# Top-32 steps of a four-layer attention and expert kernel: one element a quad moved from the causal attention stage to the third attention stage

## Chip, core and metric

The kernel runs on one core of one Trainium2 chip. The metric is the time of one execution on the device, in microseconds (us), with all inputs in the chip's memory at the start. Shorter is better.

## What is computed

The input x holds 32 elements of 128 tokens by 128 channels; a context holds 32 elements of 77 keys. Four layers follow, each an attention to the context and then a feed-forward part, all in float32 as the reference has them:

- Layer 0: 16-head attention of the normalised x to the context; then a block of its own with causal 16-head self-attention and a mixture of 8 experts (2 a token, all computed).
- Layer 1: attention to the context with ReLU on the projections; then a shared MLP and 16 routed experts with a capacity.
- Layer 2: attention to the context; then a linear layer with quantised input.
- Layer 3: 8-head attention to the context in which only the 32 keys count that rank highest in a given tensor `attention_weight` (32 x 8 x 128 x 77), and a linear layer.

Only the last layer uses that ranking, but it depends on nothing but its input, so it can be worked out at any time before layer 3:

```
rank = argsort(argsort(-attention_weight))
top_mask = rank < 32
probs = softmax(q k) * top_mask;  probs = probs / (sum(probs) + 1e-5)
```

## The kernel before

**Stages.** The program is one sequence of stages on five engines (TensorE, VectorE, ScalarE, GpSimd, and SyncE for transfers), which wait for each other by semaphores. In order they are L0x (attention to the context, layer 0), L0s (causal self-attention), L0m (experts of layer 0), L1x (attention to the context of layer 1, the third attention stage), L1a and L1b (routing and experts of layer 1), L2x (attention), L2n and L2f (quantised layer), L3 (masked attention). A stage works on 8 quads of 4 elements each. Nothing schedules the work at run time: the order on each engine is the order in which the code writes it.

**One attention stage (L0x, L0s, L1x, L2x).** All four share the same code. `tiled` writes TensorE's part, `tiled_body` has a VectorE and a ScalarE version. The unit of work is one element of a quad. For unit u, TensorE's `body` computes the first half of the scores of the next unit, `scores(nxt, 0)` (L1725 for the causal mask, L1728), transposes the maxima of this one (L1736), computes its scores again with keys on the partitions and the maxima subtracted (L1747, L1750), then the second half, `scores(nxt, 1)`, and then the values of the unit before, `values` (L1764). At fixed units the projections of the next quad come between: transposes L1557, queries L1699, keys L1704, values L1709, and the output of the quad before, L1715.

**VectorE's part in a unit**, as `body` of `tiled_body` writes it, is in this order:

1. `half_maxima(nxt, 0)`: the row maxima of 8 of the 16 heads, out of PSUM (L1091). TensorE's second half of the scores goes to the same PSUM banks and waits for it.
2. At unit 0 the normalisation statistics of the quad after next (L961, L967); in L0s also at unit 2. At unit 3 (not in L0s) `end_sum` (L1126 in L1x).
3. `take(picks, n)`: two steps of the top-32 search, if the stage has one.
4. `half_maxima(nxt, 1)`, then `pad` (L1100, L1102). TensorE's transposes of the maxima wait for these.
5. At unit 2 `end_begin` (L1117 in L0s, L1120 elsewhere), at unit 3 `values` (L1083 or L1085).
6. `take(picks, n)` again: two more steps.
7. `divide` of the unit before (L1107, L1111), which needs that unit's values from TensorE.

**The top-32 search.** `top_keys(n, slot, room)` handles element n: 8 tiles of 128 tokens by 77 keys. Four rounds each find the 8 largest numbers of a row (MAX8, L1341) and overwrite them (MATCH_VALUE_LOAD and MATCH_REPLACE8, L1339), in 16 steps of four tiles each; a last step turns what was overwritten into the mask (L1346), stored in `arena2`. Two MAX8 steps and two replacing steps make one round, so with two steps in each of the two `take` calls a unit does one round, and a quad does one element. The numbers of element n are loaded by SyncE (`load_aw`) into a ring of two slots and one spare; before the load of element n it waits until element n-2 is finished. There are two rings: RING_EARLY in `arena2`, and RING_LATE in `arena0`, which holds the experts' weights of layer 0 until L0m ends.

**Where the 32 elements are done before the change.** One a quad in L0s (0 to 7), two a quad in L0m (8 to 23, between expert steps), both with RING_EARLY; the last eight (24 to 31) in L1b, with RING_LATE.

**SyncE's order.** It issues the loads of elements 0 to 9, waits for L0x to end and loads two biases of layer 2, loads elements 10 to 23, waits for L0m to end, loads 24 and 25, then the shared and the first routed experts' weights of layer 1, and then waits for what L1a produces.

Of the kernel before, what the change touches and what calls it, by code (L numbers as in the profile page):

```python
# [83 lines left out]
def wait_apart(e, wait, passed):  # L84

    e.wait_ge(*wait)
    e.sem_inc(passed, 1)


def program(nc, a, out):  # L90
    ctx = ExitStack()
    with ctx:
# [9 lines left out]
        def every(n, **other):  # L102
# [55 lines left out]
        RING_EARLY, RING_LATE = (room.rearrange("q (s t k) -> q s t k", s=3, t=8)  # L158
                                 for room in (arena2[:].bitcast(F32)[:, 24 * 4 * SC:24 * 4 * SC + RING], arena0[:, 0:RING]))
# [18 lines left out]
        def weights_of(i):  # L178

            room = wlate[:, i * WE:(i + 1) * WE]  # L180
            return room[:, 0:F1], room[:, F1:2 * F1], room[0:FC, 2 * F1:].rearrange("p (k c) -> p k c", k=2)
# [171 lines left out]
        def _(sp):  # L353
            def load(dst, src):
                sp.dma_start(dst, src).then_inc(loaded, 16)  # L355
                N_LOADS[0] += 1
# [47 lines left out]
            def load_aw(n, room):  # L404
                if n > 1:
                    sp.wait_ge(top_step, (n - 1) * TOP_STEPS + 1)
                sp.dma_start(room[:, n % 2, :, :], a["aw"][n]).then_inc(aw_loaded[n % 2], 16)
# [3 lines left out]
            sp.wait_ge(*quad_done.at("L0s", 0, 0))  # L411
            load(bvo[:, 0, 0, :], a["bv2"].partition_broadcast(128))
            load(bvo[:, 0, 1, :], a["bo2"].partition_broadcast(128))
            for n in range(10, 24):
                load_aw(n, RING_EARLY)

            def load_gate_up(e):
                g_, u_, _ = weights_of(e % 2)
                if e > 1:
                    sp.wait_ge(*h_ps.at("L1b", 0, 2 * (e - 2) + 2))  # L420
                sp.dma_start(g_, a["w_gate"][e]).then_inc(wgu_loaded[e % 2], 16)
                sp.dma_start(u_, a["w_up"][e]).then_inc(wgu_loaded[e % 2], 16)

            def load_down(e):
                if e > 1:
                    sp.wait_ge(*y_ps.at("L1b", 0, 2 * (e - 2) + 2))
                sp.dma_start(weights_of(e % 2)[2], a["w_down"][e].rearrange("(k f) c -> f k c", k=2)).then_inc(wd_loaded[e % 2], 16)
# [8 lines left out]
                sp.dma_start(of_experts[e * CAP:(e + 1) * CAP, :].rearrange("(n p) c -> p n c", p=128), ye[e % 2]).then_inc(ye_stored[e % 2], 16)  # L436

            sp.wait_ge(*quad_done.at("L1x", 0, 0))
            for n in range(24, 26):
                load_aw(n, RING_LATE)  # L440
            g_, u_, d_ = weights_of(2)
            sp.dma_start(g_, a["sw_gate"]).then_inc(shared_loaded, 16)
# [2 lines left out]
            for e in range(2):  # L445
                load_gate_up(e)
                load_down(e)
            for sem in scattered:
                sp.wait_ge(sem, 16 * 8 * QUADS // 2)
            sp.wait_ge(*quad_done.at("L1b", 0, 0))  # L450
# [506 lines left out]
        def _(dve):  # L957
# [110 lines left out]
            def tiled_body(p):  # L1068
# [4 lines left out]
                def stats(g, k):  # L1073
                    rows = r if k else x
                    if k:
                        dve.wait_ge(*ln.normed.at(p, g, 1))
                    ln_stats(p, g, k, lambda u: rows[:, g * U + u, :])
# [10 lines left out]
                def half_maxima(g, u, half):  # L1088
                    dve.wait_ge(*s_ps.at(p, g, 2 * u + half + 1))
                    dve.wait_ge(*mpad_done.at(p, g, u))  # L1090
                    dve.tensor_reduce(nm[:, u, half * 2 * PER:(half + 1) * 2 * PER].rearrange("q (b h) -> q b h", b=2),  # L1091
                                      ps[:, GROUPS:GROUPS + 2, 0:PER * keys].rearrange("q b (h k) -> q b h k", h=PER),
                                      AX.X, ALU.max, negate=True).then_inc(max_done.sem, 1)
# [36 lines left out]
                def take(picks, n):  # L1130
                    for _ in range(n):
                        next(picks, None)

                def body(g, par, more, behind, further=True):
                    picks = top_keys(g, par, RING_EARLY) if p == "L0s" else iter(())
                    n = 2 if p == "L0s" else 0
                    for u in range(U):
                        nxt = (g, u + 1) if u + 1 < U else (g + 1, 0) if more else None
                        if nxt:
                            half_maxima(*nxt, 0)  # L1140
                        if more and further:
                            if p == "L2x" and u < 2:
                                if u == 0:
                                    combine(g + 2, par, 0, range(U))
                                else:
                                    combine(g + 2, par, 1, range(2, U))
                            if u == (2 if p == "L2x" else 0):
                                stats(g + 2, 0)
                            if p == "L0s" and u == 2:
                                stats(g + 2, 1)  # L1150
                        if behind and u == 3 and p != "L0s":
                            end_sum(g - 1)
                        take(picks, n)
                        if nxt:
                            half_maxima(*nxt, 1)
                            pad(*nxt)
                        if more and further and p == "L2x" and u == 0:
                            combine(g + 2, par, 1, range(0, 2))
                        if behind and at["o"] == (u, 1):
                            end_begin(g - 1)  # L1160
                        if more and at["v"] == (u, 1):
                            values(g + 1)
                        take(picks, n)
                        if u:
                            divide(g, par, u - 1)
                        elif behind:
                            divide(g - 1, 1 - par, U - 1)
                    for _ in picks:
                        pass
# [129 lines left out]
            def experts0(g, following=None):  # L1299

                p = "L0m"
                xs, rs = x[:, bass.ds(g * U, U), :], r[:, bass.ds(g * U, U), :]
                begin_route(p, g, E0)
                dve.wait_ge(*y_out.at(p, g, 0))
                weigh(p, g, E0)
                picks = chain(top_keys(2 * g + 8, 0, RING_EARLY), top_keys(2 * g + 9, 1, RING_EARLY))
                for e in range(E0):
                    for _ in range(4):
                        next(picks)
                    if e == E0 // 2 and following is not None:  # L1310
                        norm0(following)
                for _ in picks:
                    pass
                dve.wait_ge(*acc_done.all(p, g))
                dve.tensor_tensor(lin[:], acc, rs, ALU.add).then_inc(rt_dve.sem, 1)
                dve.wait_ge(*rt_dve.all(p, g))
                dve.tensor_tensor(xs, xs, lin[:], ALU.add).then_inc(quad_done.sem, 1)

            def top_keys(n, slot, room):


                step = [0]
                half = 4

                def after(k):

                    wait_apart(dve, (top_step, n * TOP_STEPS + (step[0] - k + 1)), dve_passed)

                wait_apart(dve, (aw_loaded[slot], 8 * n + (16, 8)[slot]), dve_passed)
                own, other = room[:, slot], room[:, 2]  # L1330
                for rd in range(TOPK // 8):
                    src, dst = (own, other) if rd % 2 == 0 else (other, own)
                    for replacing in (False, True):
                        for first in (0, half):
                            if rd or replacing:
                                after(1)
                            for i in range(first, first + half):
                                if replacing:
                                    last = dve.match_replace(dst[:, i, :], top8[:, i, :], src[:, i, :], SEEN)  # L1339
                                else:  # L1340
                                    last = dve.max(top8[:, i, :], src[:, i, :])  # L1341
                            last.then_inc(top_step, 1)
                            step[0] += 1
                            yield
                after(0)
                dve.tensor_scalar(mask[:, bass.ds(8 * n, 8), :], own, SEEN, 1.0, ALU.is_equal, ALU.subtract).then_inc(top_step, 1)  # L1346
                assert step[0] + 1 == TOP_STEPS
                yield

            def chain(*parts):  # L1350
                for part in parts:
                    yield from part
# [114 lines left out]
            for p in PHASES:  # L1467
# [52 lines left out]
                if p == "L1b":  # L1520
                    picks = chain(*(top_keys(n, n % 2, RING_LATE) for n in range(24, B)))
# [518 lines left out]
```

## Time and profile before

| | |
|---|---|
| median of 3 timed runs | 2149.93 us (2149.74 to 2154.48) |
| the profiled execution, its own time | 2145.93 us |
| its span, first to last instruction | 2144.1 us |
| TensorE (PE) busy | 1649.5 us, 77% |
| VectorE (DVE) busy | 1279.8 us, 60% |
| ScalarE (ACT) busy | 751.2 us, 35% |
| GpSimd (POOL) busy | 505.9 us, 24% |

The profile is of one execution. PE is TensorE's matrix multiplications and PEld its weight loads, which overlap. DVE, ACT, POOL and SP are the other engines. A line such as L1091 is a line of the kernel, and in an instruction's name the tile to the left of the arrow is written and the tile to the right is read. A bracket at the end of a row of the timeline gives the idle time ahead of the instruction and what ended it. The granted clock of TensorE is 1.00 at 2.4 GHz and 0.50 at 1.2 GHz.

### The profile page before, as it was taken

Reading aid. Unit: us, or ns where it says so; the run is one execution under the profiler, and the core shown is the slowest. Engines: PE = TensorE matmul, PEld = TensorE weight load, DVE = VectorE, ACT = ScalarE, POOL = GpSimd, SP = SyncE. Lnnn points to the kernel's source line nnn. Section 1 sums busy time; section 2 is a strip of 40 time slices with the busy share of each in tenths; the row PEclk is TensorE's granted clock in tenths of the full one; section 3 lists DMA queues with packets and bytes.
Section 4 is the critical chain, followed back from the end, with each engine's and each line's share of the span. In section 5 each row is a group of like instructions: output and inputs, shape, how many; then the busy total and the mean of one; then the engine's idle time right before and its main releaser. Section 6 shows DMA issues by size and latency. Waiting matters only on the chain.

```text
span 2144.1 us, 60025 instructions
## 1 busy us (share of the span) xinstructions
PE 1649.5 (77%) x22633; PEld 1143.5 (53%) x22633; DVE 1279.8 (60%) x5731; ACT 751.2 (35%) x1178; POOL 505.9 (24%) x677
## 2 busy tenths in 40 slices
PE   1888958998987888886988766599358895159995
PEld 0566644555555565564666534367236664037774
DVE  1355536868776767782555555489446655546564
ACT  0344422322324554553444222134124441025442
POOL 0211012221102132123221044400345401013343
PEclk9999878989998898896989866699669987569997
DMA  8100000000000000000000000045200000000000
GB/s 222 34 3 3 3 1 2 14 9 15 8 16 13 12 18 13 16 12 28 3 3 3 2 24 24 17 127 157 64 21 18 13 3 2 0 1 7 8 17 16
DMA packets 65936, 52.14 MB, mean 24 GB/s; under 512 B 6587, under 2 KB 58203, under 8 KB 65555
## 3 DMA queue, kind: packets, MB, share of 16 engines
q1 hardware_dynamic: 61587, 41.66, 7.0%
q0 software_dynamic: 4096, 6.86, 1.1%
q8 instruction: 189, 3.10, 0.6%
q14 instruction: 64, 0.52, 0.1%
HBM read 33.26 MB, written 16.78 MB: 23 GB/s over the span
## 4 chain that ended last, share of the span: by engine, by line
PE 65%; DVE 13%; issue 11%; ACT 6%; POOL 2%; SPq 2%; DVEq 1%; DMA 0%; POOLq 0%; ACTq 0%
PE ps L1764 11%; PE ps L1728 8%; PE ps L1747 7%; PE ps L1825 4%; PE ps L1833 4%; PE ps L1632 3%; PE ps L1901 3%; DVE arena L1339 3%; ACT arena L741 2%; PE ps L1649 2%; PE ps L1557 2%; PE ps L1715 2%; PE ps L1699 2%; PE ps L1709 2%; SPq L355 2%
## 5 line engine op out<-in xcount | busy, mean ns | idle before, releaser
L1091 DVE TENSOR_REDUCE nm<-ps 128x8 f32<-128x616 f32 (+1 forms) x256 | 231.0, 903 | 282.4 <-PE ps L1728 276.4
L826 ACT ACTIVATE pt<-ps 77x2048 f32<-77x2048 f32 (+1 forms) x128 | 239.9, 1874 | 269.3 <-PE ps L1750 269.3
L1728 PE MATMUL ps<-arena 32*128 32x308 f32 (+1 forms) x1024 | 244.2, 556 | 40.5 <-DVE nm L1091 21.7
L1339 DVE MATCH_REPLACE8 arena<-top,arena 128x77 f32<-128x77 f32 x1024 | 214.9, 224 | 0.3
L1747 PE MATMUL ps<-arena 32*77 32x128 f32 (+1 forms) x4096 | 200.5, 314 | 16.9 <-ACT mT L748 16.9
L1747 PEld LDWEIGHTS ps<-arena 32*77 32x77 f32 (+1 forms) x4096 | 145.0, 173 | 66.0 <-ACT mT L748 33.2
L1825 PE MATMUL ps<-nT,arena 128*128 128x512 f32 x256 | 149.4, 714 | 34.0 <-ACT arena L856 34.0
L1341 DVE MAX8 top<-arena 128x8 f32<-128x77 f32 x1024 | 155.6, 224 | 0.4
L1107 DVE RECIPROCAL rcd<-ps 128x128 f32<-128x128 f32 x128 | 122.3, 955 | 55.5 <-PE ps L1764 53.2
L1764 PE MATMUL ps<-pt,arena 77*32 77x128 f32 (+1 forms) x4096 | 142.7, 281 | 6.9 <-DVE arena L1111 6.9
L1833 PEld LDWEIGHTS ps<-arena 128*128 128x128 f32 x1024 | 130.0, 200 | 31.0 <-issue 30.5
L1764 PEld LDWEIGHTS ps<-pt,arena 77*32 77x32 f32 (+1 forms) x4096 | 107.0, 112 | 73.1 <-issue 72.2
L512 POOL TENSOR_SCALAR veps<-mv 128x4 f32<-128x4 f32 x72 | 13.9, 193 | 556.6 <-DVE mv L967 555.7
L1764 PE MATMUL ps<-pt,onesx 77*32 77x128 f32 (+1 forms) x4096 | 141.6, 281 | 0.0
L1728 PEld LDWEIGHTS ps<-arena 32*128 32x128 f32 x1024 | 86.4, 205 | 100.1 <-issue 93.2
L1833 PE MATMUL ps<-arena 128*128 128x128 f32 x1024 | 129.6, 282 | 0.0
L523 POOL TENSOR_TENSOR qf<-qf,arena 128x512 f32<-128x512 f32 x56 | 72.2, 1289 | 243.2 <-ACT arena L847 243.2
L1750 PE MATMUL ps<-mT,rsel 32*77 32x128 bf16 (+1 forms) x2048 | 128.0, 230 | 0.0
L1764 PEld LDWEIGHTS ps<-pt,onesx 77*32 77x32 f32 (+1 forms) x4096 | 119.3, 113 | 0.7
L748 ACT ACTIVATE mT<-ps 128x128 bf16<-128x128 bf16 x128 | 35.8, 280 | 239.2 <-PE ps L1736 239.2
L1557 PE MATMUL ps<-ident,xn 128*128 128x128 f32 x208 | 41.2, 331 | 99.7 <-issue 74.6
L790 ACT ACTIVATE pt<-ps 77x1024 f32<-77x1024 f32 x64 | 65.3, 1020 | 107.3 <-PE ps L1634 107.3
(254 smaller groups left out, 2988.1 us busy)
## 6 DMA issues: line engine op xcount, KB each, us to landing
arena<-aw_in SPq DMA_DIRECT2D x32, 308.0 KB, 2.9
to_experts<-zrow SPq DMA_DIRECT2D x1, 5120.0 KB, 20.5
arena<-to_experts SPq DMA_DIRECT2D x16, 320.0 KB, 3.2
of_experts<-arena SPq DMA_DIRECT2D x16, 320.0 KB, 2.7
arena<-ctx_in SPq DMA_DIRECT2D x2, 1232.0 KB
x_out<-x SPq DMA_DIRECT2D x8, 256.0 KB, 2.7
arena<-w_gate_in SPq DMA_DIRECT2D x16, 88.0 KB, 2.1
arena<-w_up_in SPq DMA_DIRECT2D x16, 88.0 KB, 2.0
```

The costliest lines, as they stand in the source:

```text
L826: act.activation(pt2[0:keys, u % 2, :], ps[0:keys, 0:GROUPS, :].rearrange("k b n -> k (b n)"), ACT.Exp, scale=8.0 ** -0.5).then_inc(exp_do ...
L1091: dve.tensor_reduce(nm[:, u, half * 2 * PER:(half + 1) * 2 * PER].rearrange("q (b h) -> q b h", b=2), ps[:, GROUPS:GROUPS + 2, 0:PER * key ...
L1107: dve.reciprocal(rcd[:], bankB[:, S:2 * S]).then_inc(rc_done.sem, 1)
L1339: last = dve.match_replace(dst[:, i, :], top8[:, i, :], src[:, i, :], SEEN)
L1341: last = dve.max(top8[:, i, :], src[:, i, :])
L1557: last = pe.transpose(dst[:, u * 128:(u + 1) * 128], src[:, u, :], ident[:])
L1728: last = pe.matmul(ps[:, GROUPS + b, 0:PER * keys], qt[par][rows(j), u * S:(u + 1) * S], of_keys(par)[rows(j), u].rearrange("c i k -> c (i ...
L1747: pe.matmul(ps[0:keys, j, i * S:(i + 1) * S], of_keys(par)[rows(j), u, i, :], qt[par][rows(j), u * S:(u + 1) * S], start=not own, stop=False)
L1750: last = pe.matmul(ps[0:keys, j, i * S:(i + 1) * S], rsel[rows(j), i:i + 1].to_broadcast([ROWS, keys]), mT[rows(j), u % 2, :], start=False ...
L1764: last = pe.matmul(bankB[rows(j), part * S:(part + 1) * S], onesx[0:keys, i, :] if part else vx[par][0:keys, u, h, :], pt2[0:keys, u % 2, ...
L1825: pe.matmul(psT[0][:, k, :], w1[:, i * 128:(i + 1) * 128], nT[:].rearrange("c u t -> c (u t)"), start=True, stop=True).then_inc(h_ps.sem, 1)
L1833: last = pe.matmul(psT[1][:, e % 2, u * D:(u + 1) * D], hT[:, e % 2, k, u * S:(u + 1) * S], w2[:, 2 * e + k, :], start=k == 0, stop=k == 1)
```

## The change

The eight elements that L0s handled are handled in L1x, at the same places of the same code. L0m's two elements a quad become 0 to 15, L1x takes 16 to 23 with RING_LATE, and L1b keeps 24 to 31. The loads are put in the order in which the elements are now needed. With it, each load from the third on waits as before until the element two ahead of it is finished; this places the loads of elements 2 to 15 in L0m, those of 16 and 17 behind the wait for L0m's end, and those of 18 to 25 behind the layer-1 expert weights.

```diff
             load(bvo[:, 0, 1, :], a["bo2"].partition_broadcast(128))
-            for n in range(10, 24):
+            for n in range(10, 16):
                 load_aw(n, RING_EARLY)
...
             sp.wait_ge(*quad_done.at("L1x", 0, 0))
-            for n in range(24, 26):
+            for n in range(16, 18):
                 load_aw(n, RING_LATE)
...
             for e in range(2):
                 load_gate_up(e)
                 load_down(e)
+            for n in range(18, 26):
+                load_aw(n, RING_LATE)
             for sem in scattered:
...
                 def body(g, par, more, behind, further=True):
-                    picks = top_keys(g, par, RING_EARLY) if p == "L0s" else iter(())
-                    n = 2 if p == "L0s" else 0
+                    picks = top_keys(g + 16, par, RING_LATE) if p == "L1x" else iter(())
+                    n = 2 if p == "L1x" else 0
...
-                picks = chain(top_keys(2 * g + 8, 0, RING_EARLY), top_keys(2 * g + 9, 1, RING_EARLY))
+                picks = chain(top_keys(2 * g, 0, RING_EARLY), top_keys(2 * g + 1, 1, RING_EARLY))
```

## Rows read from the trace of the kernel before

**Rows 1.** L0s, L1x: length, busy PE, PEld, DVE, ACT, POOL; granted clock, DMA, GB/s.

```profile
300.00:645.00 345.00, 302.33 (x4320) 168.16 (x4320) 247.69 (x1105) 101.47 (x112) 58.74 (x94) 0.91 0.04 10
...
973.00:1223.00 250.00, 211.31 (x4064) 152.00 (x4064) 127.78 (x283) 96.49 (x113) 49.09 (x72) 0.84 0.03 8
```

**Rows 2.** Timeline of DVE in the third attention stage: start us, length us, instruction, idle.

```profile
1135.71 0.80 DVE L1091 TENSOR_REDUCE nm<-ps 128x8 f32<-128x616 f32 x1 [1.04 <-PE ps L1728]
...
1146.62 0.80 DVE L1091 TENSOR_REDUCE nm<-ps 128x8 f32<-128x616 f32 x1 [2.15 <-PE ps L1728]
...
1160.65 0.80 DVE L1091 TENSOR_REDUCE nm<-ps 128x8 f32<-128x616 f32 x1 [3.72 <-PE ps L1728]
...
1166.18 0.80 DVE L1091 TENSOR_REDUCE nm<-ps 128x8 f32<-128x616 f32 x1 [1.04 <-PE ps L1728]
...
1171.34 0.80 DVE L1091 TENSOR_REDUCE nm<-ps 128x8 f32<-128x616 f32 x1 [1.27 <-PE ps L1728]
...
1177.51 0.80 DVE L1091 TENSOR_REDUCE nm<-ps 128x8 f32<-128x616 f32 x1 [2.18 <-PE ps L1728]
...
1185.35 0.80 DVE L1091 TENSOR_REDUCE nm<-ps 128x8 f32<-128x616 f32 x1 [3.73 <-PE ps L1728]
...
1212.33 0.96 DVE L1107 RECIPROCAL rcd<-ps 128x128 f32<-128x128 f32 x1 [1.91 <-PE ps L1764]
```

**Rows 3.** Chain of waits within the causal stage (300 to 645 us), shares by line.

```profile
by line: PE ps L1728 16.1%; PE ps L1764 13.7%; issue 10.2%; PE ps L1747 10.1%; PE ps L1725 8.1%; PE ps L1744 7.7%; DVE nm L1091 5.0%; ACT arena L741 4.3%; DVE arena L1339 3.4%; PE ps L1715 2.9%; PE ps L1704 2.8%; PE ps L1699 2.7%; PE ps L17
```

**Rows 4.** Timeline of PE in the causal stage: where it stood idle for DVE.

```profile
340.19 1.01 PE L1725 MATMUL ps<-causal,identb 128*128 128x512 bf16 x2 [1.96 <-DVE nm L1091]
...
495.66 0.60 PE L1725 MATMUL ps<-causal,identb 128*128 128x512 bf16 x2 [0.32 <-DVE nm L1091]
...
639.46 1.08 PE L1764 MATMUL ps<-pt,arena 128*32 128x128 f32 x32 [2.02 <-DVE arena L1111]
```

**Rows 5.** Timeline of DVE in the causal stage, from one second half of maxima to the next.

```profile
488.77 1.23 DVE L1091 TENSOR_REDUCE nm<-ps 128x8 f32<-128x1024 f32 x1 [1.01 <-PE ps L1728]
...
490.43 0.69 DVE L1083 TENSOR_SCALAR arena<-ps 128x512 f32<-128x512 f32 x1
491.03 0.08 DVE L1339 MATCH_VALUE_LOAD arena<-top,arena 128x8 f32 x1
...
492.69 0.95 DVE L1107 RECIPROCAL rcd<-ps 128x128 f32<-128x128 f32 x1
...
493.99 0.48 DVE L1346 TENSOR_SCALAR arena<-arena 128x616 f32 x1
494.38 1.22 DVE L1091 TENSOR_REDUCE nm<-ps 128x8 f32<-128x1024 f32 x1
495.51 0.86 DVE L961 BATCH_NORM_STATS2 stats<-x 128x6 f32 x4
...
496.87 1.22 DVE L1341 MAX8 top<-arena 128x8 f32<-128x77 f32 x8
498.00 1.21 DVE L1091 TENSOR_REDUCE nm<-ps 128x8 f32<-128x1024 f32 x1
```

**Rows 6.** DMA issues of the kernel: the loads of the top-32 input.

```profile
arena<-aw_in SPq DMA_DIRECT2D x32, 308.0 KB, 2.9
```

**Rows 7.** Timeline of PE: one idle stretch in the expert stage, two values passes in L1x.

```profile
729.24 1.06 PE L1814 MATMUL ps<-rw,nT 128*128 128x8 f32 x8 [1.89 <-ACT nT L721]
...
1084.87 1.94 PE L1764 MATMUL ps<-pt,arena 77*32 77x128 f32 x32
...
1095.93 1.08 PE L1764 MATMUL ps<-pt,arena 77*32 77x128 f32 x32
```

**Rows 8.** Columns as in rows 1: two stretches behind idle time of PE, one mid-stage.

```profile
730.20:733.60 3.40, 3.40 (x5) 1.09 (x5) 3.15 (x24) 0.00 (x0) 0.00 (x0) 0.50 0.00 0
1079.30:1095.40 16.10, 15.65 (x182) 10.43 (x184) 5.16 (x15) 3.74 (x6) 3.52 (x5) 0.50 0.01 3
...
1147.00:1195.00 48.00, 44.55 (x997) 32.89 (x991) 28.42 (x54) 22.33 (x28) 7.01 (x11) 1.00 0.01 3
```

## The prediction, made before the changed kernel ran

> **What bounds the kernel now.** I read the busy time by stage first [rows 1]. In the causal stage L0s TensorE is busy 302.3 of 345 us and VectorE 247.7; in the third attention stage L1x they are busy 211.3 and 127.8 of 250. VectorE has room in both, more in L1x: that is the case for the change. But an average does not say who waits for whom, so the timeline of VectorE in L1x comes next [rows 2]. Each of its L1091 rows is the second half of a unit's maxima, and idle time ended by TensorE's scores stands ahead of each. So TensorE sets the pace, and the distances between rows are its units: 1160.65 to 1166.18, 5.53 us (call it unit A, from element 3's maxima to those of element 0 of the next quad); to 1171.34, 5.16 (B); to 1177.51, 6.17 (C); to 1185.35, 7.84 (D). Together 24.7 us a quad.
>
> In L0s the chain of waits [rows 3] gives VectorE 5.0% in the maxima and 3.4% in MATCH_REPLACE8, 29 us of 345. The reader should not take that as what VectorE costs: the chain runs through whichever of two nearly equal paths ended last. The timeline of TensorE shows what it really lost [rows 4]: 0.32 us in mid-stage (three such gaps in the stage, 0.32, 0.32 and 0.19), 1.96 at the start, 2.02 in the last quad. TensorE bounds L0s too.
>
> **The change part by part.** *One element on VectorE.* L0s shows each piece at its place [rows 5]: eight replacements from 491.03 to 492.69, 1.66 us; eight MAX8 from 496.87 to 498.00, 1.13; the mask from 493.99 to 494.38, 0.39. A round is 2.79, an element 4 x 2.79 + 0.39 = 11.6, eight elements 92 us, moved from one stage to the other.
>
> *What L0s gains.* The mid-stage gaps go, 0.8 in all. The 1.96 at the start goes, but the same steps will stand ahead of the same wait in L1x, so I let the two cancel. Of the last quad's 2.02 I take back 1.2 of the 2.79 us of search that stands there. Sum: 2 us. Bounds: 0 and, if the chain's shares were all real, 29. I take the low end, since idle time of the pacing engine is what can be won.
>
> *What L1x loses.* VectorE works in program order, so I add up its own time for each unit from [rows 5], shortening each maxima row by 0.43, as one takes 0.80 in L1x [rows 2] and 1.23 in L0s. Second maxima and pad: 490.43 - 488.77 - 0.43 = 1.23. Replacements 1.66. Divide 493.99 - 492.69 = 1.30. First maxima 495.51 - 494.38 - 0.43 = 0.70. MAX8 1.13. Sum 6.02 for every unit. On top come 0.60 for an operation on 128x512 (491.03 - 490.43), the mask 0.39, and the statistics 1.36 (496.87 - 495.51). Hence:
> - A: with `end_begin` and `end_sum` 7.22, against TensorE's 5.53: 1.69 longer.
> - B: with `values`, mask and statistics 8.37, against 5.16: 3.21 longer; without statistics, which end with quad 5, 7.01: 1.85 longer.
> - C: 6.02 against 6.17; D: 6.02 against 7.84. Covered by TensorE; without that cover they would cost nothing more than 6.02 each.
>
> The sequence of B really stands in L0s: from 488.77 to 498.00 are 9.23 us, which is 8.37 plus the two longer maxima. There TensorE's unit is as long as that, so it hid.
>
> The slack of C and D cannot pay for A and B. TensorE's next half of scores goes into banks that the first maxima must have left, and these now stand behind `values`, replacements, divide and mask. What is late next in B is therefore TensorE itself, and behind it ScalarE's exponentials and the next divide. While it waits it is ahead by its values pass, so C and D come out a little shorter: 0 to 0.5 a quad, I take 0.2.
>
> Counts: A occurs after quads 0 to 6; quad 0 runs at half clock and hides it, so 6 x 1.69 = 10.1. B occurs seven times. At two of them TensorE branches back to its loop's head and the unit is 10.91 long already (1135.71 to 1146.62 [rows 2]), which covers 8.37; three with statistics and two without give 3 x 3.21 + 2 x 1.85 = 13.3. C and D give back 1.5. In the last quad no scores follow, and 1.66 + 2.79 us of search stand ahead of the divide that waited 1.91 [rows 2]: 2.5 longer. Sum so far 24.4.
>
> *TensorE's clock.* In B TensorE gets 5.16 us of work in 8.37, with most of the 3.2 us idle in one piece. The units above were read where the granted clock was 1.00 [rows 8], but behind an idle stretch of 1.89 us [rows 7] the granted clock was 0.50 for the next 3.4 us; behind a loop's gap it was 0.50 for 16.1 us, both the 1.2 GHz level, and a values pass took 1.94 instead of 1.08 with the C unit 11.06 long (1084.87 to 1095.93 [rows 7]) instead of 6.17. So each of the five B gaps may cost 0 to 4.9 more. I take 1.5, nearer the short row, since VectorE's pace hides some of it: 7.5.
>
> *Transfers and SyncE.* The same 32 loads of 308 KB, 2.9 us each to landing [rows 6]. A load is issued when the element two before is finished, a whole quad ahead in L1x, so I cost it at nothing; elements 16 and 17 are asked for at L0m's end, ahead of the first maxima. Were none hidden, eight would cost 23 us. The expert weights stay ahead of loads 18 to 25, and the two biases, now behind element 9 in L0m, are needed in L2x only. L0m and L1b keep their number of elements: nothing.
>
> *Sum.* -2 + 24.4 + 7.5 = +29.9 us. The profiled execution took 2145.93, so 2175.8; it lies 4.0 below the median of the runs, 2149.93, so the median should be about 2180.
>
> VectorE's busy share in L1x would be (127.8 + 92) / 250, 88%, under one. The Trainium skill (Trace Analysis, Identifying the Most-Contended Engine) looks for the engine of the highest occupancy and asks how near it is to full. By that reading L1x still fits, and the sum would be -2 alone. The rows of the single units speak against it, and with them the forecast stands; the reading is kept as the second rival.
>
> **The rivals.**
> - *TensorE stays slow.* Each B gap brings a long stretch at 1.2 GHz, as the one behind 1079 us did: 5 x 4.9 instead of 7.5 gives 2197; if A's shorter gaps do it too, up to 2215. For it: every gap of 1.9 us and more that I looked at was followed by some of it. Against: the short stretches are as many as the long ones, and in C VectorE sets the pace anyway.
> - *It fits.* VectorE makes up in C and D for A and B, as its idle 3.72 and 3.73 us ahead of A [rows 2] suggest, so a quad needs 27.6 of VectorE in what TensorE's loop gaps and slow stretches leave. Then about 2148, within 0.3%. Against: banks that must be free first.
> - *L0s gains what the chain says.* If the maxima and replacements held TensorE for all of their 29 us, L0s falls to 316. That wins as long as L1x loses less than 29: with the lower sum there, 24.4 - 5 of uncounted slack = 19, it gives 2140, faster. Against: the idle rows of TensorE, under 5 us in all.
> - *The loads come late*, so that L1x waits for transfers at each quad: up to 23 us more, 2203. Against: a quad of lead.
>
> **How the numbers follow.** Forecast, VectorE paces A and B: 0.76. Slow clock or late loads beyond the range: 0.08. It fits: 0.09. L0s gains all: 0.07. A measurement of this kernel tells about 0.3%, 6.4 us, from no change. Low end of the range: A and B at their sums less 3.5 for C and D and 8 for L0s, no clock, 14.4 above 2149.9, and 6 less for slack not seen: 2158. High end: the clock at 4.9 each, 2197, and a little of the late loads: 2202. What is left out is 0.08 above, and the last two cases below. Slower by over 0.3%: 0.76 + 0.08 and 0.02 of the cases that fit only partly, 0.86; within 0.3%: 0.08; faster: 0.06.
>
> **What would show it.** In the profile after, VectorE in L1x should have no idle time ahead of the second maxima of A and B, with these rows 7.2 and 8.4 us apart, and TensorE should stand idle for L1091 in L1x, 2 to 3 us once a quad. L1x should be some 30 us longer and L0s 1 to 4 shorter; a load should land long before its MAX8. The prediction is wrong if L1x keeps its 250 us, if L0s falls by over 8, if DMA ends VectorE's waits there, or if L1x's units are long because of the granted clock alone.

## The result, and the profile after

The changed kernel took 2203.39 us (median of 4 runs, 2197.66 to 2213.52) against 2149.84 for the kernel before in the same measurement (4 runs, 2134.74 to 2154.48). The ratio is 1.0267, with a 95% interval of 1.0203 to 1.0330: slower, by 53.5 us, where the forecast was 30 us slower. 2203 lies just above the high end of the range.

The lines of the kernel moved down by two, so L1728 of before is L1730 here, and so on. First the busy time by stage: L0s, then L1x, then one stretch of L1x that is read further down. The columns are those of [rows 1].

```profile
300.40:643.20 342.80, 303.45 (x4320) 167.99 (x4320) 157.55 (x329) 101.45 (x112) 58.74 (x94) 0.91 0.01 2
969.40:1280.50 311.10, 257.23 (x4064) 180.02 (x4064) 218.72 (x1059) 96.46 (x113) 49.08 (x72) 0.71 0.06 15
1132.70:1142.90 10.20, 9.87 (x91) 5.77 (x95) 8.48 (x47) 1.24 (x3) 3.30 (x4) 0.50 0.12 31
```

L0s went from 345.0 to 342.8 us: 2.2 shorter. L1x went from 250 to 311.1: 61 longer. In L1x TensorE issues 4064 multiplications, as before [rows 1], and yet its busy time rose from 211.3 to 257.2. The same instructions took 45.9 us longer; only the other 15 us are idle time. The granted clock fell from 0.84 to 0.71 over the stage. That is the first thing to see: three quarters of what L1x lost is TensorE working slowly, not TensorE waiting.

Now the waits of L1x, all engines (what waits, on what; us in total, times, the longest). First the kernel before, then the kernel after.

```profile
PE ps L1728 <- DVE nm L1091: 2.1, 3, 1.0
```

```profile
PE ps L1730 <- DVE nm L1093: 18.2, 15, 2.4
```

The new wait is there, TensorE for VectorE's maxima, 16 us more of it. It does not come once a quad: six of the 15 waits are in unit B of quads 1 to 7 (1.0 to 2.4 us, four of them over 2; quads are counted from 0), six in A (0.5 to 0.7), and three in quad 0, two of which stood there before. No wait for a DMA is among those of TensorE or VectorE. A single quad shows where the rest lies. The rows are the second halves of the maxima in VectorE's timeline of the kernel after, and answer to [rows 2]:

```profile
1119.75 0.80 DVE L1093 TENSOR_REDUCE nm<-ps 128x8 f32<-128x616 f32 x1 [3.39 <-PE ps L1730]
...
1126.90 0.78 DVE L1093 TENSOR_REDUCE nm<-ps 128x8 f32<-128x616 f32 x1
...
1135.39 0.78 DVE L1093 TENSOR_REDUCE nm<-ps 128x8 f32<-128x616 f32 x1
...
1144.59 0.80 DVE L1093 TENSOR_REDUCE nm<-ps 128x8 f32<-128x616 f32 x1 [2.25 <-PE ps L1730]
...
1154.02 0.80 DVE L1093 TENSOR_REDUCE nm<-ps 128x8 f32<-128x616 f32 x1 [3.39 <-PE ps L1730]
```

The units are A 7.15, B 8.49, C 9.20 and D 9.43 us, where before they were 5.53, 5.16, 6.17 and 7.84. Ahead of the maxima that end A and B VectorE has no idle time: there it sets the pace, at nearly the 7.22 and 8.37 that the prediction added up. Ahead of those that end C and D it stands idle and waits for TensorE. C and D became 4.6 us longer in spite of that. TensorE's timeline in the same quad says why:

```profile
1126.03 1.08 PE L1766 MATMUL ps<-pt,arena 77*32 77x128 f32 x32
...
1133.03 1.40 PE L1730 MATMUL ps<-arena 32*128 32x308 f32 x4 [2.34 <-DVE nm L1093]
1134.36 1.94 PE L1766 MATMUL ps<-pt,arena 77*32 77x128 f32 x32
...
1149.34 1.74 PE L1717 MATMUL ps<-wx,arena 128*128 128x128 f32 x8 [1.32 <-ACT arena L743]
```

In unit B TensorE waits 2.34 us. Behind that wait the values pass takes 1.94 instead of 1.08, and the third row of the first fence gives the stretch: 10.2 us at a granted clock of 0.50, the 1.2 GHz level, with TensorE busy for 9.87 of them. In D there is a second, shorter stretch at 0.50, behind the wait of 1.32 for ScalarE's keys. That wait stood there before as well, but then the lower level followed only one of six such waits.

The same distances, summed over L1x for the profiled executions of the two kernels (differences of the maxima's start times, as above; "ends" is what lies before the first of them, from L1x's first multiplication, and behind the last, to the next stage's first; all in us):

| | A | B | C | D | ends | L1x against before |
|---|---|---|---|---|---|---|
| before | 42.5 | 54.2 | 53.8 | 62.2 | 35.2 | |
| after | 48.3 | 68.6 | 75.1 | 76.2 | 40.8 | +61 |
| forecast of after, less before | +10.1 | +13.3 | -1.5 for C and D | | +2.5 | +24.4, and +7.5 for the clock |
| measured, less before | +5.8 | +14.4 | +21.3 | +14.0 | +5.6 | +61 |

A, B and the ends were forecast at +25.9 and came to +25.8. C and D were forecast at -1.5, with 7.5 for the clock, and came to +35.3.

### The profile page after: what moved, and what is told of

Its sections match the earlier page's. It is cut to its first block, busy times and chain, and to the rows that moved or that the text cites. A ratio compares the mean times of both kernels' runs of the same rounds, so it can differ in the third digit from the quotient of the medians.

```text
span 2199.8 us, 60025 instructions
## 1 busy us (share of the span) xinstructions
PE 1693.7 (77%) x22633; PEld 1169.2 (53%) x22633; DVE 1282.1 (58%) x5731; ACT 751.0 (34%) x1178; POOL 505.6 (23%) x677
## 4 chain that ended last, share of the span: by engine, by line
PE 64%; DVE 14%; issue 11%; ACT 5%; POOL 2%; SPq 2%; DVEq 1%; DMA 0%; POOLq 0%; ACTq 0%
PE ps L1766 11%; PE ps L1730 8%; PE ps L1749 7%; PE ps L1827 4%; PE ps L1835 4%; PE ps L1634 3%; DVE arena L1341 3%; PE ps L1903 3%; ACT arena L743 2%; PE ps L1651 2%; PE ps L1559 2%; PE ps L1717 2%; PE ps L1701 2%; SPq L355 2%; PE ps L1746 2%
## 5 line engine op out<-in xcount | busy, mean ns | idle before, releaser
L1730 PE MATMUL ps<-arena 32*128 32x308 f32 (+1 forms) x1024 | 253.6, 576 | 56.6 <-DVE nm L1093 38.0
L1749 PE MATMUL ps<-arena 32*77 32x128 f32 (+1 forms) x4096 | 209.3, 324 | 16.9 <-ACT mT L750 16.9
L1749 PEld LDWEIGHTS ps<-arena 32*77 32x77 f32 (+1 forms) x4096 | 150.0, 180 | 70.9 <-issue 38.4
L1766 PE MATMUL ps<-pt,arena 77*32 77x128 f32 (+1 forms) x4096 | 150.4, 292 | 6.0 <-DVE arena L1113 6.0
L1730 PEld LDWEIGHTS ps<-arena 32*128 32x128 f32 x1024 | 88.7, 211 | 120.8 <-issue 95.4
L1766 PEld LDWEIGHTS ps<-pt,arena 77*32 77x32 f32 (+1 forms) x4096 | 112.2, 116 | 76.1 <-issue 74.6
L1766 PE MATMUL ps<-pt,onesx 77*32 77x128 f32 (+1 forms) x4096 | 150.0, 292 | 0.0
L1835 PEld LDWEIGHTS ps<-arena 128*128 128x128 f32 x1024 | 129.7, 199 | 30.4 <-issue 29.9
L1766 PEld LDWEIGHTS ps<-pt,onesx 77*32 77x32 f32 (+1 forms) x4096 | 126.0, 118 | 1.7
L1559 PE MATMUL ps<-ident,xn 128*128 128x128 f32 x208 | 43.1, 343 | 99.6 <-issue 74.8
```

Of the source, the lines that this page charges most:

```text
L1559: last = pe.transpose(dst[:, u * 128:(u + 1) * 128], src[:, u, :], ident[:])
L1730: last = pe.matmul(ps[:, GROUPS + b, 0:PER * keys], qt[par][rows(j), u * S:(u + 1) * S], of_keys(par)[rows(j), u].rearrange("c i k -> c (i ...
L1749: pe.matmul(ps[0:keys, j, i * S:(i + 1) * S], of_keys(par)[rows(j), u, i, :], qt[par][rows(j), u * S:(u + 1) * S], start=not own, stop=False)
L1766: last = pe.matmul(bankB[rows(j), part * S:(part + 1) * S], onesx[0:keys, i, :] if part else vx[par][0:keys, u, h, :], pt2[0:keys, u % 2, ...
L1835: last = pe.matmul(psT[1][:, e % 2, u * D:(u + 1) * D], hT[:, e % 2, k, u * S:(u + 1) * S], w2[:, 2 * e + k, :], start=k == 0, stop=k == 1)
```

## Experiments

The theory (1) was that one wait of TensorE in unit B each quad lets its clock fall, and that C and D pay for it. The rival (2) was that VectorE's added work itself makes the units long. All ratios are to the kernel before, measured beside it on the same chip. Each windows row below is L1x, from a point in the idle time ahead of its first multiplication to one in the idle time behind its last, with the columns of [rows 1]. L2x is timed together with the quantised layer behind it.

**The two kernels once more, unchanged**, to see what repeats.

> The kernel before once more, unchanged, to see how much the stages' lengths and clocks vary between two profiled executions of the same code. Every theory expects 2135 to 2168; L0x 250 to 265, L1x 245 to 262, L2x with its tail 355 to 375, the other stages within 2 us.

> The changed kernel once more, unchanged, to see whether the length of L1x repeats. Every theory expects 2190 to 2215; L1x 300 to 312 us at a clock of 0.70 to 0.75, L1a and L1b within 2 us, L0x and L2x between 250 and 265 and between 355 and 375.

```profile
977.70:1227.80 250.10, 211.37 (x4064) 152.06 (x4064) 127.66 (x283) 96.48 (x113) 49.17 (x72) 0.84 0.03 8
```

```profile
981.10:1288.40 307.30, 251.32 (x4064) 175.64 (x4064) 218.40 (x1059) 96.41 (x113) 49.09 (x72) 0.73 0.06 15
```

They took 2150.68 and 2216.65 us. The second is a little above what was expected of it, since other stages with unchanged code, L0x and L2x, were 9.6 and 5.8 us longer than in the first profile of the changed kernel. L1x repeats within 4 us, and its sums for A, B, C, D within 1.5 (48.3, 68.5, 75.2, 74.8).

**The changed kernel without the search.** In top_keys, called for L1x:

```
-                for rd in range(TOPK // 8):
+                if not search:
+                    dve.sem_inc(top_step, TOP_STEPS - 1)
+                    step[0] = TOP_STEPS - 1
+                for rd in range(TOPK // 8 if search else 0):
```

> The changed kernel with the 16 search steps of elements 16 to 23 left out in L1x (their masks are not computed; the last step, the loads and all waits stay). Measures everything but the search in L1x. Theory 1 (VectorE's program order makes TensorE wait in L1x, and the granted clock falls behind the waits): the whole loss goes, 2144 to 2150 us, L1x back at about 249 us. Theory 2 (VectorE's time alone, the clock is incidental): the same. Rival 3 (the loads come late, or their new places on the queue hold something up): the time stays above 2165 us, with VectorE or TensorE waiting for a transfer in L0m or L1x.

```profile
975.10:1243.80 268.70, 229.79 (x4064) 163.56 (x4064) 130.97 (x291) 96.42 (x113) 50.82 (x72) 0.78 0.06 17
```

Measured: 2163.45 us, ratio 1.0046 (1.0004 to 1.0087). Some 45 of the 53.5 us go with the search steps; the loads and the mask step, which stay, cost no more than the remaining 8. But the expectation, 2144 to 2150, was missed: the kernel is still 8 us slower than before, and in the profile its L1x is 19 longer, with TensorE busy 18 us longer at a clock of 0.78. Two stretches at 0.50 account for most of it: behind the wait of TensorE for ScalarE in unit D of quad 0, which is 1.48 us here and 1.49 before, the clock is 0.50 for 34.1 us (10.2 before), and at the second loop branch for 17.1 (6.8 before). Within the first of these, units B and C of quad 1 take 9.19 and 11.53 us (5.28 and 6.04 before), with no wait of TensorE for VectorE in them. Why the stretches are longer was not settled; the moved loads are not ruled out.

**TensorE kept at work in the wait.** The changed kernel, with eight multiplications whose results nobody uses, in unit B of L1x:

```
+                        if p == "L1x" and u == 0:
+                            pe.wait_ge(*vtmp_done.at(p, g, 1))
+                            for _ in range(8):
+                                pe.matmul(bankA, identb[:], causal[:, 0, :].unsqueeze(1).to_broadcast([S, PER, S]), start=True, stop=True)
```

> The changed kernel with eight extra bf16 matrix products of 512 columns on TensorE in unit B of every L1x quad, where it waits for VectorE (1.7 us at the full clock, into a PSUM bank that is free there; nothing reads them). VectorE's work is unchanged. Theory 1: the wait no longer lowers the granted clock, L1x goes from a clock of 0.72 to 0.85 or more and gets 15 to 30 us shorter, the kernel 2173 to 2190 us. Theory 2: TensorE has only more work, VectorE sets the pace as before: 2200 to 2215 us.

```profile
981.90:1263.10 281.20, 232.06 (x4128) 160.59 (x4128) 216.84 (x1059) 96.48 (x113) 49.16 (x72) 0.85 0.06 17
```

Measured: 2194.69 us, ratio 1.0186 (1.0116 to 1.0257). L1x is 29.9 us shorter than in the changed kernel with more work in it, and the clock is back at 0.85. VectorE's work is unchanged. Summed as in the table, A is 52.6, B 72.2, C 46.9, D 69.1. C, the unit behind the wait, fell from 75.1 to 7 us below the 53.8 of before. These 7 lie in quads 0 and 3, where the kernel before has slow stretches of its own that are shorter here. D stays longer than before: in five quads it takes 9.3 to 9.4 us. The whole kernel missed the 2173 to 2190 expected. This profile's L0x and L2x are 10 and 16 us longer than in that of the changed kernel, and the gain over the changed kernel's ratio is not clear of the noise, as the two intervals overlap.

**One wait and no search.** The kernel before, with a write of 3,200 columns on VectorE ahead of the first maxima in unit B of L1x:

```
+                        if p == "L1x" and u == 0:
+                            dve.memset(r[:, 0:25, :], 0.0)
```

> The kernel before, with one memset of 3200 columns (about 2.75 us, an unused tile) on VectorE ahead of the first maxima in unit B of every L1x quad; no search is moved. A wait of the same place and size as in the changed kernel, without the rest of its VectorE work: 5.58 + 2.75 = 8.3 us for B, A, C and D without any. Theory 1: at five of the eight quads B is 2 to 3 us longer, and the clock falls behind it, which makes C and D longer by 4 to 6 us more: 2149.8 + 14 + 25, about 2180 to 2195 us, and a clock of 0.72 to 0.78 in L1x. Theory 2: B alone is longer, 2158 to 2168 us, clock near 0.84.

```profile
979.50:1279.50 300.00, 246.74 (x4064) 172.75 (x4064) 149.47 (x291) 96.47 (x113) 49.18 (x72) 0.74 0.03 7
```

```profile
1143.80 0.79 PE L1730 MATMUL ps<-arena 32*128 32x308 f32 x4 [2.70 <-DVE nm L1091]
1144.51 1.94 PE L1766 MATMUL ps<-pt,arena 77*32 77x128 f32 x32
```

Measured: 2211.22 us, ratio 1.0271 (1.0198 to 1.0344): more than either theory expected. 8 x 2.73 = 22 us of VectorE work made L1x 50 us longer, and TensorE's timeline (second fence) shows the picture of the changed kernel: a wait of 2.70, then the values pass at 1.94. Such a wait, of 2.70 to 2.77 us, stands in five of the quads; quad 0 has one of 1.25, and the two quads with a loop branch have none. Summed as in the table, B is 18.5 longer than before and C 28.0.

**The same wait, filled.** That write, and the eight multiplications in the same wait.

> The kernel before with the 2.73 us write of VectorE in unit B of L1x (the run that made L1x 298 us long at a mean clock of 0.74), and eight multiplications of 512 columns on TensorE (0.379 us each in the earlier run with them, 3.0 in all) in that same wait, results unused. Theory 1 (most of the loss is TensorE at 1.2 GHz after the wait): the write still costs its time once a quad, 8 x 2.7 = 22 us, and the rest goes: L1x 266 to 280 at a clock of 0.82 or more, ratio 1.008 to 1.016. Theory 2 (VectorE's write itself costs the 50 us through the order of work): L1x stays at 295 us or more, ratio 1.023 or more.

```profile
978.30:1237.00 258.70, 215.67 (x4128) 150.32 (x4128) 148.60 (x291) 96.42 (x113) 49.12 (x72) 0.90 0.03 8
```

```profile
1118.30 1.90 PE L1781 MATMUL ps<-causal,identb 128*128 128x512 bf16 x8
...
1121.06 0.79 PE L1730 MATMUL ps<-arena 32*128 32x308 f32 x4 [0.86 <-DVE nm L1091]
1121.78 1.08 PE L1766 MATMUL ps<-pt,arena 77*32 77x128 f32 x32
```

Measured: 2168.30 us, ratio 1.0078 (1.0035 to 1.0121). L1x is 258.7, shorter than theory 1 had it. Of the 50 us that the write cost, 41 go when TensorE works through the wait: what is left of it is 0.86, and the next values pass takes 1.08 (second fence). By units, B is 20.8 longer than before, the 22 us of the write; C is 8.1 shorter and A 3.8. Nearly 11 of these 12 us lie in quad 0 and behind the first loop branch, where the kernel before has slow stretches of its own; in other quads TensorE, with its clock up, catches up by 0.2 to 0.4 us a quad. So of the 50 us some 21 are the write and some 29 the clock behind its wait. This settles it for a single wait: theory 2 would have kept L1x at 295 or more.

**The same work at another place.** The write of 3,200 columns in unit D, where TensorE waits for ScalarE and VectorE is idle. It stands behind the unit's first maxima here, and ahead of them in the run in B:

```
+                        if p == "L1x" and u == 2:
+                            dve.memset(r[:, 0:25, :], 0.0)
```

> The kernel before with the same 3,200-column write of VectorE (2.73 us) once a quad of L1x, but in unit D, where TensorE waits for ScalarE's keys and VectorE has 3.7 us idle, and not in unit B. No search is moved. Theory 1 (what counts is whether TensorE is made to wait): no wait of TensorE for VectorE appears, L1x stays at 248 to 262 us, the time is that of the kernel before within 0.5%, ratio 0.995 to 1.005. Theory 2 (eight times 2.73 us of VectorE's work are paid wherever they stand): +15 to +22 us, ratio 1.007 to 1.010. If it costs the same 50 us as in unit B, both fall.

```profile
971.90:1217.20 245.30, 205.85 (x4064) 148.46 (x4064) 149.13 (x291) 96.43 (x113) 49.08 (x72) 0.86 0.03 9
```

The timeline of VectorE, one unit D with the write and the three units behind it:

```profile
1149.86 2.73 DVE L1154 MEMSET r<- 128x3200 f32 x1 [0.61 <-issue]
1152.96 0.80 DVE L1091 TENSOR_REDUCE nm<-ps 128x8 f32<-128x616 f32 x1 [0.38 <-PE ps L1730]
...
1158.50 0.80 DVE L1091 TENSOR_REDUCE nm<-ps 128x8 f32<-128x616 f32 x1 [1.04 <-PE ps L1730]
...
1163.65 0.80 DVE L1091 TENSOR_REDUCE nm<-ps 128x8 f32<-128x616 f32 x1 [1.26 <-PE ps L1730]
...
1169.82 0.80 DVE L1091 TENSOR_REDUCE nm<-ps 128x8 f32<-128x616 f32 x1 [2.18 <-PE ps L1730]
```

Measured: 2152.87 us, ratio 1.0012 (0.9978 to 1.0045): nothing. The profile's L1x is if anything shorter than before's (the profiled execution took 2139.55 us). The idle time that ends D fell from 3.73 [rows 2] to 0.38, and A, B and C kept their 5.54, 5.15 and 6.17 us. VectorE is busy for 149.1 us of L1x here and 149.5 with the write in B; one costs nothing and the other 50. Whether the unit or the place ahead of the first maxima, for which TensorE's next scores wait, makes the difference was not tested apart.

**A shorter wait.** The write in unit B with 1,152 columns, 1.0 us.

> The kernel before with a shorter write of VectorE, 1,152 columns, about 1.0 us, once a quad in unit B of L1x. Theory 1 (a wait of TensorE of 2 us and more brings a long stretch at 1.2 GHz): the wait is about 0.5 to 1.0 us, the clock mostly holds, L1x 252 to 268 us, ratio 1.002 to 1.008. Rival (any wait at this place tips the clock, whatever its length): L1x 285 to 300 us, ratio 1.018 to 1.028, nearly as with the 2.7 us write. Without a clock effect: at most 8 x 1.0 = 8 us.

```profile
979.20:1242.10 262.90, 221.45 (x4064) 158.34 (x4064) 135.22 (x291) 96.41 (x113) 49.08 (x72) 0.81 0.03 8
```

```profile
1124.12 0.79 PE L1730 MATMUL ps<-arena 32*128 32x308 f32 x4 [0.56 <-DVE nm L1091]
1124.83 1.08 PE L1766 MATMUL ps<-pt,arena 77*32 77x128 f32 x32
```

Measured: 2163.53 us, ratio 1.0067 (1.0027 to 1.0107), as theory 1 expected. The wait is 0.56 and the values pass behind it keeps its 1.08. A wait at this place does not by itself bring slow work; L1x is 13 us longer, against 50 with the long one.

**The search spread by slack.** The changed kernel, with 2, 4, 8 and 2 of its 16 search steps in units B, C, D and A instead of 4 each:

```
-                    n = 2 if p == "L1x" else 0
+                    at_unit = ((1, 2), (2, 4), (4, 1), (1, 1)) if p == "L1x" else ((0, 0),) * U
...
-                        take(picks, n)
+                        take(picks, at_unit[u][0])
...
-                        take(picks, n)
+                        take(picks, at_unit[u][1])
```

> The changed kernel with the same 16 steps a quad in L1x at other places: 8 in unit D, where TensorE waits for ScalarE anyway, 4 in C, 2 in A, 2 in B (the changed kernel has 4 in each). VectorE's sum a quad stays at 27.6 us, so TensorE must be held up by about 3 us a quad, but in pieces under 1 us. Theory 1: no long wait, so the clock stays up, L1x loses 15 to 25 us instead of 60: 2160 to 2175 us. Theory 2 (VectorE's sum decides): the same work, about the same loss, 2195 to 2210 us.

```profile
980.30:1264.50 284.20, 237.15 (x4064) 166.78 (x4064) 216.42 (x1059) 96.41 (x113) 50.69 (x72) 0.77 0.06 17
```

```profile
1137.79 0.79 PE L1730 MATMUL ps<-arena 32*128 32x308 f32 x4 [0.89 <-DVE nm L1093]
1138.51 1.08 PE L1766 MATMUL ps<-pt,arena 77*32 77x128 f32 x32
1139.41 1.31 PE L1766 MATMUL ps<-pt,onesx 77*32 77x128 f32 x32
1141.70 1.40 PE L1730 MATMUL ps<-arena 32*128 32x308 f32 x4
```

Measured: 2188.11 us, ratio 1.0184 (1.0128 to 1.0240): better than the change by 27 us of L1x, worse than the 2160 to 2175 expected. A fell back to 44.0 us and B to 63.2, but C is still 66.2 and D 70.9. A wait of 0.89 stays in B (second fence); behind this one the clock fell a little later, behind others of 0.90, 0.97 and 1.12 in this stage it held. Part of the miss is there without the search too: units B and C of quad 1 take 9.19 and 11.53 us, in both runs, 9.4 more than before, and again in a stretch of 34.1 us at 0.50. For the rest, VectorE's 27.6 us a quad are more than the 24.7 of TensorE's units: a whole element a quad is more than this stage's slack.

**A version that beats both.** Half an element a quad in L0x and in L1x, in units C and D alone; one a quad in L0s, as before; one instead of two in the routed stage L0m. The core of the edit to the changed kernel:

```
+                    first, before_, room = (0, 0, RING_EARLY) if p == "L0x" else (20, 12, RING_LATE)
...
+                    return top_keys(el + first, 0, room, lambda n: (aw_single, 16 * (n - (first - before_)) + 16), part), ((0, 2), (2, 2), (2 + par, 0), (0, 0))
...
-                picks = chain(top_keys(2 * g, 0, RING_EARLY), top_keys(2 * g + 1, 1, RING_EARLY))
+                picks = top_keys(g + 12, 0, RING_EARLY, lambda n: (aw_single, 16 * (n - 8) + 16))
```

> A version that might beat both: half an element a quad in L0x and L1x, put in units C and D alone, one element a quad in L0s as in the kernel before, one a quad instead of two in the routed stage L0m, the rest as it was. Theory 1 (VectorE has spare time in C and D only, so work there is free; in L0m TensorE and ScalarE wait for VectorE, so work taken out there comes back): L0x and L1x each 0 to 10 us longer, L0s unchanged, L0m 20 to 60 us shorter, total 2090 to 2140, ratio 0.97 to 0.995. Rival (TensorE's clock drops after any added wait in L0x and L1x): each of these 20 to 40 us longer, which takes back L0m's gain: ratio 0.995 to 1.02.

Stage L0m and stage L1x of this kernel, and a wait of L0m; then L0m of the kernel before and the same wait:

```profile
653.70:957.30 303.60, 267.99 (x1376) 187.18 (x1376) 139.48 (x1046) 169.93 (x416) 81.83 (x72) 0.88 0.03 8
...
957.30:1221.70 264.40, 225.20 (x4064) 161.28 (x4064) 172.76 (x671) 96.42 (x113) 49.09 (x72) 0.80 0.05 13
```

```profile
ACT L879 <- DVE lg L1239: 21.3, 7, 3.1
```

```profile
645.00:972.90 327.90, 272.95 (x1376) 188.30 (x1376) 235.56 (x1822) 170.16 (x416) 81.85 (x72) 0.87 0.05 14
```

```profile
ACT L866 <- DVE lg L1203: 39.1, 7, 6.1
```

Measured: 2133.75 us against 2154.78, ratio 0.9898 (0.9859 to 0.9937): faster than the kernel before by 1%, and than the changed one by some 3.6% (0.9898 / 1.0267 = 0.964). L0m gave back 24 us, as ScalarE and behind it TensorE wait less for VectorE. L0x (6) and L1x (14, above the 0 to 10 expected) were longer in the profile, of an execution that took 2151.64 us. In L1x TensorE's busy time accounts for all 14, as its multiplications are the same; B's sum is 54.0, as before. The 14 are slow clock, and not VectorE's order.

## Why the prediction was off

**Right: what bounds the stages, and L0s.** L0s gained 2.2 us for the 2 forecast. Its three mid-stage gaps for VectorE, 0.8 us, are gone. At its start the wait of 1.96 fell only to 1.06, and the last quad gave back 0.9 for the 1.2 forecast. The chain's 29 us were not to be had, and with that the rival "L0s gains what the chain says" falls.

**Right: VectorE paces A and B.** The sums of 7.22 and 8.37 stand against 7.15 and 8.49, with no idle time ahead, and TensorE waits for the maxima in B, as named, though not in every quad for 2 to 3 us, and in A for another 0.5 to 0.7. Over the stage A, B and the ends were right in sum, though not singly: A's first unit, 9.26 us before, took 5.90 after, 3.4 given back that were not forecast (the other six lost 9.2, for 10.1), and the ends cost 3 more.

**Wrong: the size of the term for TensorE's clock.** It was five gaps at 1.5 us. The forecast bounded a gap by 0 and 4.9, and took the low part because in C VectorE would set the pace anyway. It did not: in C VectorE needs 6.0 us, and with TensorE at 1.2 GHz the six C units from quad 2 on took 9.1 to 10.6 (one of them, behind a loop branch, had been 11.07 before). In D another 1.6 came in four quads and more in two, mostly behind the wait for ScalarE that had nearly always been harmless; this was not foreseen at all. C and D came to +35.3 where -1.5 and 7.5 were allowed, 29.3 too little. In the profiled spans, 2199.8 - 2144.1 = 55.7 for a forecast of 29.9, the error is 25.8: these 29.3, less 3.3 by which the stages of unchanged work were shorter, and some 0.2 elsewhere. With the wait filled, L1x lost 31.3 us (281.2 - 249.9), 7 more than the 24.4 forecast without the clock; the 29.9 above that are the clock's. Of the 7, 4.7 lie in B, which the eight multiplications may have made longer.

The two accounts of L1x do not contradict each other. By TensorE's rows 46 us are slow work and 15 idle; by the filled run about 30 hang on the clock behind B's wait, and 31 on VectorE and what slow work is left. Where VectorE would have held TensorE up anyway, slow work fills a wait. One may not add the two.

**The rivals.** "TensorE stays slow" (2197, up to 2215) is what happened in kind, at 4.6 us a quad in the quad shown, near its 4.9; it had been given too little chance. That the time fell into its span is in part luck: 5 x 4.9 = 24.5 stands against 36.8 in C and D, over the forecast without the clock; D's waits for ScalarE were not in it, and A's gaps, its reason for 2215, turned out at 0.5 to 0.7 us, and the clock held behind each that no loop branch followed. "It fits" falls: VectorE is busy 218.7 of 311.1 us, 70%, and the stage is 61 us longer. The reading by occupancy that the prediction drew from the Trainium skill (Perfetto Trace Analysis, Identifying the Most-Contended Engine), by which the stage fits, is contradicted here: L1x with 149 us of VectorE work was as long as before or 50 us longer by place alone. "The loads come late" falls too: a load still takes 2.8 us to landing in the median, and neither VectorE nor TensorE waits for one in L1x.

```profile
arena<-aw_in SPq DMA_DIRECT2D x32, 308.0 KB, 2.8
```

A warning is in the Trainium skill (TensorE: Matmul & The Clock Gate, A second HAM failure mode: psum-queue depth-cycling): in a kernel that cycled through PSUM banks, short idle times of TensorE between groups of multiplications made its clock swing between its two levels, while the median multiplication was as long as at full clock. The trace agrees about the swing, 0.84 falling to 0.71 over L1x. Here the loss does show in the lengths: the values pass is 1.08 us in both kernels where the clock is 1.00, and 1.94 behind the wait.

**Left open.** Why the kernel without the search still loses 8 us, and with it why the stretch at 0.50 that begins in quad 0 is 34.1 us long in two kernels and 10.2 in most others; why D's wait of 1.32 is followed by slow work each time in the changed kernel, five times of six even with B's wait filled, and once of six before; why waits of about 0.9 us in B were followed by slow work in one quad and not in others.

## What to carry to other kernels

Cost a new wait of TensorE by what it does to the units behind it, at the slow length of their rows, and not by its own length: here 2.3 us of waiting brought 4.6 us more. Before moving work onto an engine with spare time, read unit by unit where that time lies; the same 2.73 us cost nothing in one unit, behind its first maxima, and 6 us a quad in another, ahead of them. Where the wait can't be avoided, test once with unused work for TensorE in it: that parts the clock from the order of work in one run, if the units are compared one by one, as the unused work can shorten slow stretches elsewhere too.

## What the runs showed of the hardware that was not expected

- Waits of TensorE of 2.70 to 2.77 us in five of eight quads, and one of 1.25, from 22 us of VectorE work, made a stage of 250 us 50 longer; with multiplications nobody uses in the wait it was 9 longer. Part of that, some 11 us, is that these multiplications also shortened slow stretches the stage had anyway.
- Stages of unchanged code vary with the clock between executions: L0x between 249 us (46 of them at 0.50) and 263 (75), and L2x with the quantised layer between 356 (182) and 373 (210) over the profiled executions, whereas L1a and L1b, also unchanged, stayed within 2.1. A single profile can't judge a change of 10 us in the whole kernel.
